# Layer 0 messages: one-hots from keys repeated on all partitions by DMA, with two more pair buffers in PSUM

## What was changed

The keys of the edges, sorted, are also kept as a column of integers in DRAM (`dst_row`). ScalarE's queue loads, for each group, 128 keys repeated on all 128 partitions (`keyb`, 512 bytes a partition, four slots), two steps ahead. VectorE compares them with the node number of its own partition in that tile (`own`, made once); the four spreading matmuls are gone, and the PSUM that they used holds two more pair buffers. SyncE still loads the records.

```diff
@@ prepare_edges
+                sp.dma_start(net.dst_row[0:E, :].rearrange("(p c) o -> p (c o)", p=E // 400),
+                             ins["dst"].rearrange("(p c) -> p c", p=E // 400)).then_inc(row_stored, 16)
...
@@ spread_stage
-        rel_ps = [net.ps(f"sp_rel_ps{s}", [P, JB * P], c) for s in range(2)]
-        row_ps = [net.ps(f"sp_row_ps{s}", [P, 2, 512], c) for s in range(2)]
+        row_ps = [net.ps(f"sp_row_ps{s}", [P, 2, 512], c) for s in range(4)]
...
+        def pair(u, h):
+            return 2 * (u % 2) + h
...
@@ tensor
-            def spread_rel(j, u):
-
-                i, s = SR * j + u, u % 2
-                pe.wait_ge(rel_ready, SR // 2 * j + u // 2 + 1)
-                if has(j, u, -2):
-                    pe.wait_ge(hot_ready, i - 1)
-                for q in range(JB):
-                    last = pe.matmul(rel_ps[s][:, q * P:(q + 1) * P], rel[:, u, q:q + 1].broadcast_to([P, P]),
-                                     net.ident[:, :], start=True, stop=True)
-                last.then_inc(rel_spread, 1)
...
-                if has(j, u, -1):
-                    pe.wait_ge(msgs_ready, 2 * i + h - 1)
+                if has(j, u, -2):
+                    pe.wait_ge(msgs_ready, 2 * i + h - 3)
...
@@ scalar
+            def load_keys(j, u):
+                i = SR * j + u
+                if has(j, u, -SK):
+                    act.wait_ge(hot_ready, i - SK + 1)
+                for q in range(JB):
+                    e = act.value_load(erow[0:1, bass.ds(JB * i + q, 1)], min_val=0, max_val=TOTAL - P)
+                    act.dma_start(keyb[:, u % SK, q, :],
+                                  net.dst_row[bass.ds(e, P), :].rearrange("n o -> o n").broadcast_to([P, P]))\
+                        .then_inc(key_loaded[u % SK], 16)
+
+            for u in range(SK - 2):
+                load_keys(0, u)
+
             def body(j, u):
                 i = SR * j + u
+                if has(j, u, SK - 2):
+                    load_keys(*at(j, u, SK - 2))
...
@@ vector
-                dve.wait_ge(rel_spread, i + 1)
-                if has(j, u, -2):
-                    dve.wait_ge(rows_done, 2 * i - 2)
-                dve.tensor_scalar(hotT[:, s, :, :].rearrange("p q n -> p (q n)"), rel_ps[s][:, :], net.part[:, 0:1],
-                                  None, ALU.is_equal).then_inc(hot_ready, 1)
+                dve.wait_ge(key_loaded[s], 128 * j + 64 * (u // SK) + 64)
+                if has(j, u, -SK):
+                    dve.wait_ge(rows_done, 2 * (i - SK) + 2)
+                dve.tensor_tensor(hotT[:, s, :, :], keyb[:, s, :, :],
+                                  own[:, bass.ds(JB * i, JB)].unsqueeze(2).broadcast_to([P, JB, P]), ALU.is_equal)\
+                    .then_inc(hot_ready, 1)
```

More of the change, by code:

```diff
@@ L101, in constants @@
         pad_i = net.sb("pad_i", [P, ER], I32, c)
+        no_key = net.sb("no_key", [P, ER], I32, c)
         pad = {w: net.sb(f"pad{w}", [P, n, w], F32, c) for _, w, n in net.pads}
@@ L114, in _ @@
             pool.iota(pad_i[:, :], pattern=[[1, ER]], base=E, channel_multiplier=ER)
+            pool.iota(no_key[:, :], pattern=[[0, ER]], base=-1, channel_multiplier=0)
             pool.iota(part_i[:, :], pattern=[[0, 1]], base=0, channel_multiplier=1).then_inc(ramps_made, 1)
@@ L143, in _ @@
                              pad[w][:, :, :]).then_inc(pads_stored, 16)
-            sp.wait_ge(pads_stored, 16 * len(net.pads))
+            sp.wait_ge(ramps_made, 1)
+            sp.dma_start(net.dst_row[E:TOTAL, :].rearrange("(p j) o -> p (j o)", j=ER), no_key[:, :]).then_inc(pads_stored, 16)
+            sp.wait_ge(pads_stored, 16 * len(net.pads) + 16)
 def prepare_edges(net, ins, rec_dst, scheds, layers, fills, first, tab):
@@ L212, in prepare_edges @@
             first_scaled = net.sem("first_scaled", c)
+            row_stored = net.sem("row_stored", c)
             weights_loaded = net.sem("weights_loaded", c)
@@ L279, in _ @@
                 sp.wait_ge(weights_loaded, 16 * n)
+                sp.wait_ge(row_stored, 16)
             n_weights = sum(UP * (w.shape[0] // UP) for lay in layers for _, w in lay["chunks"].values()) \
@@ L463, in prepare_edges @@
             raw_pos = net.sb("raw_pos", [EP, 2, GC], I32, c)
+            raw_key = net.sb("raw_key", [EP, 2, GC], I32, c)
             raw_copied = net.sem("raw_copied", c)
@@ L480, in load @@
                         sp.wait_ge(moves[s], free)
-                    sp.dma_start(raw_rec[:, s, :, :], raw[:, bass.ds((2 * j + s) * GC, GC), :])\
+                    cols = bass.ds((2 * j + s) * GC, GC)
+                    sp.dma_start(raw_rec[:, s, :, :], raw[:, cols, :]).then_inc(raw_loaded[s], 16)
+                    sp.dma_start(raw_key[:, s, :], ins["dst"].rearrange("(p c) -> p c", p=EP)[:, cols])\
                         .then_inc(raw_loaded[s], 16)
@@ L491, in loads @@
                         for s in range(2):
-                            load(j, s, 16 * GC * j)
+                            load(j, s, 32 * GC * j)
                 if_moved(sp, loads)
@@ L499, in place @@
                         act.wait_ge(moves[s], free)
-                    act.wait_ge(raw_loaded[s], 16 * j + 16)
+                    act.wait_ge(raw_loaded[s], 32 * j + 32)
                     act.activation(raw_pos[:, s, :], pos["dst"][:, bass.ds((2 * j + s) * GC, GC)], ACT.Copy)\
@@ L508, in all_places @@
                         for s in range(2):
-                            place(j, s, 16 * GC * j)
+                            place(j, s, 32 * GC * j)
                 if_moved(act, all_places)
@@ L513, in _, with scatter_columns @@
             def _(pool):
-                if_moved(pool, lambda: scatter_columns(pool, "dst", rec_dst, raw_pos, raw_rec, pos_ready, moves))
-def scatter_columns(pool, tag, rec, places, recs, ready, scattered):
+                if_moved(pool, lambda: scatter_columns(pool, "dst", rec_dst, raw_pos, raw_rec, pos_ready, moves, net.dst_row,
+                                                        raw_key))
+def scatter_columns(pool, tag, rec, places, recs, ready, scattered, key_row, keys):
     turn = Count(pool, f"{tag}_turn", 0)
@@ L525, in scatter_columns @@
             for q in range(GC):
-                pool.indirect_dma_start(rec, bass.IndirectOffsetOnAxis(ap=places[:, s, q:q + 1], axis=0),
-                                        recs[:, s, q, :], None).then_inc(scattered[s], 16)
+                to = bass.IndirectOffsetOnAxis(ap=places[:, s, q:q + 1], axis=0)
+                pool.indirect_dma_start(rec, to, recs[:, s, q, :], None).then_inc(scattered[s], 16)
+                pool.indirect_dma_start(key_row, to, keys[:, s, q:q + 1], None).then_inc(scattered[s], 16)
     for s in range(2):
-        pool.wait_ge(scattered[s], 16 * EC // 2)
+        pool.wait_ge(scattered[s], 16 * EC)
 def spread_stage(net, rec, sched, tab, made):
@@ L539, in spread_stage @@
     erow, trow, tbase = sched
-    SR, SO = 8, 4
+    SR, SO, SK = 8, 4, 4
     NJS, REST = NS // SR, NS % SR
@@ L544, in spread_stage @@
         recs = net.sb("sp_recs", [P, SR, JB, RW], F32, c)
+        keyb = net.sb("sp_keyb", [P, SK, JB, P], I32, c)
+        own = net.sb("sp_own", [P, NC], F32, c)
         rel = net.sb("sp_rel", [P, SR, JB], F32, c)
@@ L548, in spread_stage @@
         place = net.sb("sp_place", [P, SR, JB], I32, c)
-        hotT = net.sb("sp_hotT", [P, 2, JB, P], F32, c)
-        by_dist = net.sb("sp_by_dist", [P, 2, 2, D], F32, c)
+        hotT = net.sb("sp_hotT", [P, SK, JB, P], F32, c)
+        by_dist = net.sb("sp_by_dist", [P, 4, 2, D], F32, c)
         cross = net.sb("sp_cross", [P, 2, 2, VD], F32, c)
@@ L553, in spread_stage @@
         to = net.sb("sp_made", [P, SO, JB, BW], F32, c)
-        rel_ps = [net.ps(f"sp_rel_ps{s}", [P, JB * P], c) for s in range(2)]
-        row_ps = [net.ps(f"sp_row_ps{s}", [P, 2, 512], c) for s in range(2)]
+        row_ps = [net.ps(f"sp_row_ps{s}", [P, 2, 512], c) for s in range(4)]
         to_zero = net.sem("sp_to_zero", c)
         rec_loaded = [net.sem(f"sp_rec_loaded{s}", c) for s in range(SR)]
+        key_loaded = [net.sem(f"sp_key_loaded{s}", c) for s in range(SK)]
+        own_ready = net.sem("sp_own_ready", c)
         rel_ready = net.sem("sp_rel_ready", c)
-        rel_spread = net.sem("sp_rel_spread", c)
         hot_ready = net.sem("sp_hot_ready", c)
@@ L612, in take_rows @@
                 pe.wait_ge(hot_ready, i + 1)
-                if has(j, u, -1):
-                    pe.wait_ge(msgs_ready, 2 * i + h - 1)
+                if has(j, u, -2):
+                    pe.wait_ge(msgs_ready, 2 * i + h - 3)
                 for n in range(2):
-                    last = pe.matmul(row_ps[h][:, n, 0:FW], hotT[:, u % 2, 2 * h + n, :],
+                    last = pe.matmul(row_ps[pair(u, h)][:, n, 0:FW], hotT[:, u % SK, 2 * h + n, :],
                                      tab[:, bass.ds(tiles[n], 1), :].rearrange("p a f -> p (a f)"),
@@ L619, in take_rows @@
                 last.then_inc(rows_done, 1)
```

(27 more changed lines are left out.)

## The program it belongs to

```python
row, col = (edge_index[0], edge_index[1])        # src, dst
r_vec = edge_attr_tensor[:, :3]
dist = edge_attr_tensor[:, 3:4]
e0 = dist
e1 = r_vec[:, None, :]
xj0, xj1 = _split(node_features[col])
m0, m1 = _tp(xj0, xj1, e0, e1, wm000, wm011, wm101, wm110)
d0, d1 = _lin(xj0, xj1, lm0, lm1)
msgs = _merge(m0 + d0, m1 + d1)
agg = jax.ops.segment_sum(msgs, row, num_segments=N)
```

## Baseline

| | |
|---|---|
| median of 3 runs | 7622.91 us (7600.2 to 7626.36) |
| profiled execution | 7582.34 us, span 7580.5 us |
| granted clock, mean of the span | 0.891 |
| PE busy | 5605.4 us (74%) |
| DVE busy | 5282.0 us (70%) |
| POOL busy | 3504.2 us (46%) |
| ACT busy | 1931.2 us (25%) |
| DMA queue q1 (hardware) | 513588 packets, 14.0% of 16 engines |
| DMA queue q0 (software) | 165504 packets, 17.4% of 16 engines |

### Its profile

How to read it: one execution, slowest core, us unless ns; L and a number is a source line. 1 busy time by engine, 2 the same in 40 slices (tenths; PEclk the granted TensorE clock), 3 DMA queues, 4 the chain that set the end, 5 groups by cost and what they waited for, 6 DMA issues and landing times. The chain is left out here.

```text
span 7580.5 us, 117502 instructions
## 1 busy us (share of the span) xinstructions
PE 5605.4 (74%) x26404; PEld 3383.4 (45%) x26405; DVE 5282.0 (70%) x11104; ACT 1931.2 (25%) x6578; POOL 3504.2 (46%) x3457
## 2 busy tenths in 40 slices
PE   5067777776777887888887777777779976666667
PEld 3034444444663444555554555555544433333334
DVE  9445555555557888899997455555479988788884
ACT  1112222221000011343433322232211114444443
POOL 0045555553000000777776177777700017777772
PEclk9988888888998998999999598989899988888886
DMA  1222222223663222333335133333532322222234
GB/s 50 81 56 66 67 67 67 67 68 112 200 198 98 90 90 66 87 87 87 88 87 72 53 77 76 76 76 76 69 97 99 103 76 78 75 78 79 78 77 63
DMA packets 682819, 635.96 MB, mean 84 GB/s; under 512 B 400061, under 2 KB 592939, under 8 KB 682567
## 3 DMA queue, kind: packets, MB, share of 16 engines
q0 software_dynamic: 165504, 342.48, 17.4%
q1 hardware_dynamic: 513588, 289.31, 14.0%
q10 hardware_dynamic: 3600, 2.46, 0.1%
HBM read 500.46 MB, written 110.77 MB: 81 GB/s over the span
## 5 line engine op out<-in xcount | busy, mean ns | idle before, releaser
L926 POOL DMA_INDIRECT e_rows<-table,e_far x2640 | 2725.0, 1032 | 2933.9 <-PE e_recT_ps L1102 1203.8
L1157 PE MATMUL e_agg_ps<-e_msg,e_hot 128*128 128x385 f32 (+1 forms) x3520 | 1435.5, 557 | 550.5 <-DVE e_msg L1066 455.5
L735 POOL DMA_INDIRECT made<-sp_made,sp_place x808 | 777.7, 962 | 1016.6 <-DVE sp_made L708 806.6
L1157 PEld LDWEIGHTS e_agg_ps<-e_msg,e_hot 128*128 128x128 f32 x3520 | 718.4, 214 | 1173.4 <-issue 889.6
L616 PE MATMUL sp_row_ps<-tab,sp_hotT 128*128 x1616 | 836.1, 659 | 52.9 <-issue 32.8
L1151 PE MATMUL e_agg_ps<-e_msg,e_hot 128*128 128x288 f32 x1760 | 679.1, 472 | 195.0 <-DVE e_msg L1046 172.0
L1599 DVE TENSOR_TENSOR n_odd<-n_xrep,n_arep 128x3072 f32<-128x3072 f32 (+1 forms) x260 | 539.1, 2074 | 138.3 <-PE n_uv_ps L1336 93.2
L1599 DVE TENSOR_TENSOR n_even<-n_xrep,n_arep 128x2048 f32<-128x2048 f32 x260 | 593.9, 2284 | 54.8 <-DMA n_xrep<-n_flat 54.7
L604 PE MATMUL sp_rel_ps<-ident,sp_rel 128*128 128x128 f32 x1616 | 267.8, 318 | 397.6 <-DVE sp_rel L659 397.6
L645 ACT ACTIVATE sp_by_dist<-sp_row_ps,sp_recs 128x160 f32<-128x160 f32 x808 | 274.6, 391 | 1083.2 <-PE sp_row_ps L616 1083.2
L1146 PE MATMUL e_agg_ps<-e_rows,e_hot 128*128 128x160 f32 x1760 | 445.0, 339 | 131.5 <-DMA e_rows<-table,e_far 115.0
(11 more groups left out here) (314 smaller groups left out, 8347.7 us busy)
## 6 DMA issues: line engine op xcount, KB each, us to landing
e_recs<-made SPq DMA_DIRECT2D x220, 400.0 KB
n_xrep<-n_flat SPq DMA_DIRECT2D x520, 128.0 KB
e_rows<-table,e_far POOLq DMA_INDIRECT x2640
n_arep<-n_flat SPq DMA_DIRECT2D x260, 128.0 KB
e_recs<-rec_dst SPq DMA_DIRECT2D x440, 46.0 KB
sp_recs<-rec_dst SPq DMA_DIRECT2D x808, 11.5 KB
made<-sp_made,sp_place POOLq DMA_INDIRECT x808
rec_dst<-dst_piece SPq DMA_DIRECT2D x16, 561.5 KB
```

Source lines behind the costliest of these rows:

```text
L735: pool.indirect_dma_start(made, bass.IndirectOffsetOnAxis(ap=place[:, u, q:q + 1], axis=0), to[:, u % SO, q, :], None).then_inc(stored[u % ...
L926: pool.indirect_dma_start(rows[:, u, q, :], None, table[0:NT * P, :], bass.IndirectOffsetOnAxis(ap=far[:, u, q:q + 1], axis=0))\
L1157: last = pe.matmul(agg_ps[m][:, 0:C], hot[:, m, q, :], msg[:, m, q, 0:C], start=(q == 0), stop=(q == JB - 1))
```

## On the chip

The kernel now needs 2.8% less time.

The changed kernel takes 7400.39 us (median of 4 runs, 7392.34 to 7420.53), the kernel before 7617.14 us (median of 4): ratio 0.9722, 95% interval 0.9695 to 0.9749, so 2.8% faster; the medians lie 217 us apart.

What follows compares the result with a forecast made beforehand. ScalarE's issuing was to bound spread_stage: a step of 6.81 us falls to 6.2, a gain of 0.61 us x 202 = 123 us, and 7623 - 123 gives 7500 us, range 7320 to 7760.

Steps and rivals of the forecast that it cites:

- the limiting engine: In spread_stage after the change: ScalarE becomes the limit, at 6.0 to 6.4 us a step.
- The chain that goes: In spread_stage: TensorE's spreading matmuls (1.34 us a step) and VectorE's 0.9 us wait go; the comparison stays about 0.75 us.
- The mis-sized term: ScalarE's step in spread_stage: four loads of 1.11 us (4.4 us), two pairs of scalings and a copy, 6.0 us together.
- the case that issuing is cheap: In spread_stage: GpSimd's 5.1 us and TensorE's low-clock stretches set the step, near 5.3 us; the kernel takes 7320 us.
- The rival, shared making of descriptors: SyncE's and ScalarE's loads share descriptor making: 8.9 us a step, about 8040 us; partial sharing 7.2 us, 7700; slower 0.24.
- The two added buffers: In spread_stage: they let TensorE run a step ahead, so its remaining waits can hide too; no size given.
- Preparing the column of keys: Making `dst_row` adds next to nothing to the kernel's time.

## Review

### Why the prediction was right in direction and range, and where it was wrong

The prediction: 7500 us, 7320 to 7760, faster with a chance of 0.63. Measured: 7400.39 us against 7617.14 us. The direction and the limiting engine were right; the gain came out nearly twice the forecast, from errors that partly cancel.

**The main cause of the gain.** The stage of layer 0's messages became 220.5 us shorter (1393.9 to 1173.4 us in the profiled executions). Two parts of the change bring this, and a run that kept the key loads but took back the two added PSUM buffers parts them: its stage took 1301.7 us and the kernel 7513.03 us (ratio 0.9897 to before). So 92 us come from making the one-hots without TensorE's spreading matmuls and the wait for them, and 128 us from the two buffers, which let TensorE run a step further ahead. The 92 us are what is left after the holes described below, of some 100 us. How much the buffers would bring with the spreading matmuls still there was not tried. By their declared shapes the two added buffers take 8 KB a partition of PSUM, twice the 4 KB that the spreading matmuls had held, so the freed space alone would have paid for one of them.

**The chain that goes.** Right: the spreading matmuls (1.34 us a step of TensorE) and VectorE's wait of 0.9 us are gone, and the comparison of 0.75 us "stays about as long": 0.69 us.

**What sets the step afterwards.** The prediction said ScalarE, at 6.0 to 6.4 us a step, from four loads of 1.11 us and 1.6 us of arithmetic. The engine was right, the size was not, and a second term was missing. The mean step is 5.73 us (349 scatters in 500 us), and it is made of two things:

- Seven steps of eight have a mean of 5.17 us. In them ScalarE waits for nobody: over some 1000 us of the stage it waited for other engines less than 5 us in all. The mis-sized term is the sum, 6.0 us, which puts the loads and the arithmetic end to end. A load of 1.11 us is 0.34 us of DMA issue behind 0.77 us in which its address is fetched, and the address of a step's first load is fetched while the scalings of the step before are still computed. So the four loads take 3.8 us from the first issue to the end of the last, the copy and the scalings 1.4 us, and the next load is issued 0.2 us before the last scaling ends. GpSimd happens to be as full, with four scatters of 0.99 us and 0.3 us between them, 5.2 us: with one key load a step in place of four, ScalarE had 3.8 us a step to spare and these steps still took 5.20 us. The prediction had GpSimd's 5.1 us as the floor, for the case that issuing is cheap.
- Once in eight steps ScalarE starts nothing new for 3.0 to 4.9 us. With the longer step at the stage's start this costs 106 us in all. The prediction had no such term. The pause stands directly behind the branch that closes ScalarE's loop. With the four loads in it the loop's code is fetched again at each turn (5 packets of instructions a turn; 2 packets in the whole stretch before the change), two of the packets come inside each pause, and it ends 1.2 to 1.5 us after the second. The kernel before goes on 0.22 us after the same branch. With ScalarE's loop turning once in 32 steps the pauses came every 32 steps, the other steps stayed at 5.17 us and the kernel took 7286.7 us (ratio 0.9593, against 0.9722). With one load a step, whose loop body is shorter, the pauses and all but 3 of 116 packets were gone and it took 7267.59 us (ratio 0.9557). That run also issued fewer DMAs; the one with the long loop did not.

The two errors pull opposite ways: 6.2 us where 5.17 us was right, and 0.5 us a step that was left out. So the forecast gain of 123 us came out at about 217 us.

**The rival, shared making of descriptors.** The prediction's way to end slower was that loads on two queues delay each other, up to 8.9 us a step. It fell. At the start of the stage both queues issue at once, with nothing to wait for:

```profile
428.47 11.83 ACTq L641 DMA_DIRECT2D sp_keyb<-dst_row  x12
428.52 11.73 SPq L610 DMA_DIRECT2D sp_recs<-rec_dst  x11
```

From one start to the next these are 1.03 us for ScalarE's loads and 1.09 us for SyncE's (medians), side by side; SyncE alone, before the change, had 1.09 us too. The Trainium skill, DMA: Bandwidth & Descriptors, Issuing engines are not separate DMA queues, says that starting DMAs on several engines at once saves only the time that the sequencer takes to start them, and that this is usually small beside the DMA itself. The trace agrees with the first part. Here the time is not small: four loads took 3.8 us of ScalarE's time in a step of 5.73 us, and eight on one queue would be nearly 9 us by an estimate from 1.11 us each.

**The two added buffers.** The prediction said only that TensorE's remaining waits "can hide too" with them, and gave no price. They are the larger half of the gain, 128 us of 220.5: without them TensorE waited 181.8 us in 500 for the messages of the step before. The Trainium skill, Perfetto Trace Analysis, Matmul Optimizations, advises to use all eight PSUM banks. The run with two buffers in place of four, which leaves four banks empty, agrees: it is 127 us slower than the changed kernel by ratios.

**Preparing the column of keys.** The prediction put this at next to nothing, which was a little low: the stage starts 6 to 8 us later in three runs and 19 us in a fourth, of 7400.

### What to carry to other kernels

Before work is put on an idle engine's queue, reckon its whole round, arithmetic and issuing, against the floor that the other engines set, and ask which parts of it overlap: here the address of the first load was fetched under the scalings. Then look at the length of the loop body that results: if the page shows instruction packets that were not there before, and one step in every turn is long with "issue" as the cause, look at the rows of the loop's line in the trace. If the engine pauses behind its branch, make the body shorter or turn less often. A second set of buffers can be worth more than the work that was removed to make room for it; take it back alone to see.

### What the runs showed of the hardware

- A loop body with four register reads and four DMA issues in each of eight steps made ScalarE fetch code at every turn: 5 packets of 8 KB (0.95 MB / 116) and a pause of 3.0 to 4.9 us behind the branch. By the records of the trace this body is 310 instructions a turn. With one read and one issue in a step it is 142, the instruction queue carried 3 packets in 1050 us, and ScalarE paused 0.2 us. SyncE's body, in the changed kernel, is 234 and paused 0.25 to 0.3 us behind each jump. Where between 234 and 310 the limit lies, and whether it is the same for both engines, was not measured.
- One load of 512 keys on 128 partitions took 0.34 us to issue, as one of 128 keys does. What each load costs beyond that is its address from a register: 0.77 us of register instructions, 0.28 us of them the read from SBUF.
- The granted clock from 1000 to 1500 us was 0.83 before (TensorE busy 392.5 us) and 0.91 after (336.0 us); it was 0.90 with the two added buffers taken back (310.1 us), and 0.96 with one load a step (326.8 us) and with the long loop (342.1 us). So TensorE's busy time alone does not order these clocks. The mean row matmul went from 663 ns before to 617 after, and to 574 and 586 ns in the last two. This is not what made those two faster than the changed kernel: there ScalarE had waited for TensorE's rows only 0.6 us in the 500.
